# Attention and gated FFN layer pipelined over 16 sequences: v's products and the Gelus moved within the body, matmuls that nobody reads left out

### What is the reference?

```python
B, N, C, H, D, HID = 16, 512, 128, 16, 8, 512

def attn(x):
    q, k, v = moveaxis((x @ qkv_w + qkv_b).reshape(B, N, 3, H, D), 2, 0)      # after moving: b h n d
    a = softmax(einsum('bhnd,bhmd->bhnm', q, k) * D ** -0.5, axis=-1)
    return einsum('bhnm,bhmd->bnhd', a, v).reshape(B, N, C) @ proj_w + proj_b

def tlin(x, w, s):                          # ternary weights, one scale for each output
    return einsum('bsi,oi->bso', x, w) * s

def ffn(x):
    h = silu(tlin(x, w1_w, w1_s)) * tlin(x, w2_w, w2_s)    # 128 -> 512
    h = gelu(tlin(h, h1_w, h1_s))                          # 512 -> 512, first layer
    h = gelu(tlin(h, h2_w, h2_s))                          # 512 -> 512, second layer
    return tlin(h, w3_w, w3_s)                             # 512 -> 128

x = x + layernorm(attn(layernorm(x)))
out = x + layernorm(ffn(layernorm(x)))
```

### What does the change do?

The six-matmul groups of `stay_busy` go, both of them. The products of v move from steps 31 to 34 of body b-1 to steps 0 and 1 of body b, with the copy of v and its placing by GpSimd. The second hidden layer is spread over steps 4 to 33 in place of 4 to 29, and its blocks are emptied into a buffer of their own, `pre2`. The Gelu after the second layer moves from step 34 to step 55, the Gelu after the first writes `gated`; the third block of the first hidden layer is done in two steps in place of eight, and all blocks end at step 59 in place of 63. The gates are emptied one step later. `o_group` gets two halves with a semaphore each, and `y_post` and `proj_out` are no longer parts of `o_chan`. Not shown are the names of semaphores, the waits of the first three bodies, where matmuls that nobody reads remain, and the counts that follow the move of v.

```diff
@@ -29,16 +29,16 @@
 FILLS = (
-    [("w3", -3, "act", 1), ("w3T", -3, "dve", 1), ("h2_0", -2, "act", 0), ("xT", 1, "act", 1), ("max1", 0, "act", 1),
-     ("h2_1", -2, "act", 0), ("q", 1, "act", 1), ("proj", -1, "act", 1), ("projT", -1, "act", 1), ("h2_2", -2, "act", 0),
-     ("k", 1, "act", 1), ("max2", 0, "act", 1), ("h2_3", -2, "act", 0), ("x2T", -1, "act", 0), ("v", 1, "dve", 1)]
+    [("v", 0, "dve", 0), ("w3", -3, "act", 1), ("w3T", -3, "dve", 1), ("xT", 1, "act", 1), ("max1", 0, "act", 1), ("h2_0", -2, "act", 0),
+     ("q", 1, "act", 1), ("proj", -1, "act", 1), ("projT", -1, "act", 1), ("h2_1", -2, "act", 0),
+     ("k", 1, "act", 1), ("max2", 0, "act", 1), ("h2_2", -2, "act", 0), ("x2T", -1, "act", 1), ("h2_3", -2, "act", 0)]
     + [(f"{n}{o}", -1, e, bank) for o in range(HC) for n, e, bank in (("gate", "act", 1), ("up", "dve", 0))]
-    + [("max3", 0, "act", 1), ("h1_0", -1, "act", 0), ("h1_1", -1, "act", 0), ("max0", 1, "act", 1),
-       ("h1_2", -1, "act", 0), ("h1_3", -1, "act", 0)]
+    + [("max3", 0, "act", 1), ("h1_0", -1, "act", 0), ("h1_1", -1, "act", 1), ("h1_2", -1, "act", 0),
+       ("max0", 1, "act", 0), ("h1_3", -1, "act", 1)]
 )
-H2_STEPS = [(0, 4, 4), (1, 8, 4), (2, 12, 8), (3, 20, 10)]
-H1_STEPS = [(0, 44, 4), (1, 48, 4), (2, 52, 8), (3, 60, 4)]
+H2_STEPS = [(0, 4, 8), (1, 12, 8), (2, 20, 8), (3, 28, 6)]
+H1_STEPS = [(0, 44, 4), (1, 48, 6), (2, 54, 2), (3, 56, 4)]
@@ -119,6 +119,7 @@
         pre = sb("pre", [P, HC, N])
+        pre2 = sb("pre2", [P, HC, N])
         gated = sb("gated", [P, HC, N])
@@ -148,14 +149,14 @@
         max_split = sb("max_split", [P, 2, NT, MROWS, 4])
-        o_group = sb("o_group", [P, N])
+        o_group = sb("o_group", [P, 2, N])
         o_chan = sb("o_chan", [P, 2, N])
...
-        y_post = o_chan[:, 0, :].rearrange("p (k c) -> p k c", c=C)
+        y_post = sb("y_post", [P, NT, C])
         mid_norm = y_post
-        proj_out = o_chan[:, 1, :]
+        proj_out = sb("proj_out", [P, N])
         ffn_out = turned
@@ -328,28 +329,27 @@
-                wait_apart(sp, (o_emptied, 4 * j + g + 1), (o_scaled, j),
-                           *([(emptied["act"], fill_count(j, "x2T", "act"))] if valid(j - 1) else []))
+                wait_apart(sp, (o_emptied, 4 * j + g + 1), (oT_split, j))
                 for i in range(4):
                     h = 4 * g + i
-                    sp.dma_start(o_chan[D * h:D * h + D], o_group[32 * i:32 * i + 2 * D, :]).then_inc(o_moved, 16)
+                    sp.dma_start(o_chan[D * h:D * h + D], o_group[32 * i:32 * i + 2 * D, g % 2, :]).then_inc(o_moved[g % 2], 16)
...
                 move_max(b, 1)
-                move_max(b, 2)
                 if valid(b + 2) and (not isinstance(b, int) or b + 2 >= 1):
...
                     sp.dma_start(x_in[:], xr[b + 2]).then_inc(x_in_loaded, 16)
+                if valid(b - 3):
+                    wait_apart(sp, (out_added, b - 2))
+                    sp.dma_start(outr[b - 3], y_out[:]).then_inc(out_stored, 16)
+                move_o(b, 0)
+                move_max(b, 2)
                 if valid(b):
...
                     sp.dma_start(x_res[:], xr[b]).then_inc(x_res_loaded, 16)
-                if valid(b - 3):
-                    wait_apart(sp, (out_added, b - 2))
-                    sp.dma_start(outr[b - 3], y_out[:]).then_inc(out_stored, 16)
                 move_kq(b + 1, 0)
-                move_o(b, 0)
                 move_o(b, 1)
@@ -437,6 +445,13 @@
             def fill(b, u):
+                if u in (0, 1) and valid(b):
+                    bank = begin(b, "v") if u == 0 else fill_ps[:, bank_of("v"), :]
+                    for k in (2 * u, 2 * u + 1):
+                        last = split_product(bank[:, P * k:P * k + P],
+                                             [(lambda u: xT[:, u, P * k:P * k + P], lambda v: qkvp[:, v, 2 * C:3 * C])])
+                    if u == 1:
+                        last.then_inc(fill_done, 1)
                 if u == 5 and valid(b - 3):
@@ -463,26 +478,17 @@
                     turn(b, "projT", lambda k: proj_out[:, P * k:P * k + P])
-                if 4 <= u < 30 and valid(b - 2):
-                    if u < 6:
-                        wait(pe, hid_hi_done, 6 * (b - 2) + u + 1)
-                    if u in (6, 7):
-                        wait(pe, hid_lo_dve, 3 * (b - 2) + u - 4)
-                    if u == 7:
+                if 4 <= u < 34 and valid(b - 2):
+                    if u in (4, 7):
+                        wait(pe, hid_hi_done, 6 * (b - 2) + 5 + (u - 4) // 3)
+                    if u == 9:
+                        wait(pe, hid_lo_dve, 3 * (b - 2) + 3)
+                    if u == 11:
                         wait(pe, hid_lo_pool, 5 * (b - 2) + 5)
                     hidden(b, "h2", h2T, hid_a, H2_STEPS, u)
-                if 31 <= u < 35 and valid(b + 1):
-                    k = u - 31
-                    bank = begin(b, "v") if k == 0 else fill_ps[:, bank_of("v"), :]
-                    last = split_product(bank[:, P * k:P * k + P],
-                                         [(lambda u: xT[:, u, P * k:P * k + P], lambda v: qkvp[:, v, 2 * C:3 * C])])
-                    if k == NT - 1:
-                        last.then_inc(fill_done, 1)
                 if u == 32 and valid(b - 1):
...
                     turn(b, "x2T", lambda k: mid_norm[:, k, :])
-                if u == 34 and valid(b - 1):
-                    stay_busy(b, "up0", 6)
                 if 35 <= u < 43 and valid(b - 1):
@@ -492,7 +498,7 @@
                     last.then_inc(fill_done, 1)
-                if u >= 44 and valid(b - 1):
+                if u >= 44 and any(c[1] <= u < c[1] + c[2] for c in H1_STEPS) and valid(b - 1):
                     if u < 47:
@@ -510,8 +516,6 @@
                         last.then_inc(fill_done, 1)
-                if u == 3 and valid(b - 2):
-                    stay_busy(b, "h2_0", 6)
                 if isinstance(b, int):
@@ -591,16 +595,16 @@
                 act.wait_ge(pv_done, 16 * j + 4 * g + 4)
-                wait(act, o_moved, 64 * (4 * j + g))
-                nc.scalar.activation(o_group[:], o_ps[:], ACT.Identity).then_inc(o_emptied, 1)
-            def gelu(last):
+                wait(act, o_moved[g % 2], 64 * (2 * j + g // 2))
+                nc.scalar.activation(o_group[:, g % 2, :], o_ps[:], ACT.Identity).then_inc(o_emptied, 1)
+            def gelu(last, dst, src):
                 act.wait_ge(emptied["act"], last)
                 for half in (slice(0, 2), slice(2, 4)):
-                    nc.scalar.activation(acts[:, half, :], pre[:, half, :], ACT.Gelu).then_inc(gelu_done, 1)
+                    nc.scalar.activation(dst[:, half, :], src[:, half, :], ACT.Gelu).then_inc(gelu_done, 1)
             def empty_h2(b, o):
-                empty(b, f"h2_{o}", pre[:, o, :], scale=sh2[:, o:o + 1])
+                empty(b, f"h2_{o}", pre2[:, o, :], scale=sh2[:, o:o + 1])
@@ -617,9 +621,7 @@
-                    if valid(b - 3):
-                        wait(act, last_lo_done, 2 * (b - 2))
-                    gelu(fill_count(b - 1, "h1_3", "act"))
+                    gelu(fill_count(b - 1, "h1_3", "act"), gated, pre)
                 if u == 3 and valid(b - 3):
@@ -627,7 +629,10 @@
                     empty_o(b, (u - 20) // 16)
-                if u == 7 and valid(b - 2):
+                if u == 11 and valid(b - 2):
+                    if valid(b - 3):
+                        wait(act, gelu_done, 4 * (b - 2))
                     empty_h2(b, 0)
@@ -642,22 +647,19 @@
                 if u == 18 and valid(b - 1):
-                    empty(b, "projT", o_chan[:, 0, :])
-                if u in (11, 19, 29) and valid(b - 2):
-                    empty_h2(b, {11: 1, 19: 2, 29: 3}[u])
+                    empty(b, "projT", y_post.rearrange("p k c -> p (k c)"))
                 if u == 24 and valid(b + 1):
...
                     empty(b, "x2T", turned[:])
-                if u == 34 and valid(b - 2):
-                    gelu(fill_count(b, "h2_3", "act"))
-                if u in (34, 37, 39, 41) and valid(b - 1):
-                    o = (u - 34) // 2
-                    if u == 34 and valid(b - 2):
-                        wait(act, gelu_done, 4 * (b - 1))
+                if u in (19, 27, 33) and valid(b - 2):
+                    empty_h2(b, {19: 1, 27: 2, 33: 3}[u])
+                if u in (35, 37, 39, 41) and valid(b - 1):
+                    o = (u - 35) // 2
+                    if u == 35 and valid(b - 2):
+                        wait(act, gelu_done, 4 * (b - 2) + 2)
                     empty(b, f"gate{o}", pre[:, o, :], scale=s1[:, o:o + 1])
@@ -665,13 +667,18 @@
                     nc.scalar.activation(pre[:, o, :], pre[:, o, :], ACT.Tanh, scale=0.5).then_inc(tanh_done, 1)
-                if u in (44, 46) and valid(b - 2):
-                    half = (u - 44) // 2
+                if u == 55 and valid(b - 2):
+                    if valid(b - 3):
```

(66 more changed lines are left out.)

### What did one profiled run look like?

The page is one execution under the profiler, slowest core; times in us unless marked ns, Lnnn a source line. Parts: engine busy times, 40 slices in busy tenths (PEclk is TensorE's granted clock), DMA queues, the critical chain, the costliest instruction groups (busy, mean ns, idle before and its releaser), DMA issues.

```text
span 1492.4 us, 25465 instructions
## 1 busy us (share of the span) xinstructions
PE 1392.2 (93%) x7474; PEld 705.1 (47%) x7474; DVE 1091.3 (73%) x1887; ACT 1007.2 (67%) x1686; POOL 498.4 (33%) x633
## 2 busy tenths in 40 slices
PE   7989999999999999999999999999999999999785
PEld 4444444544445454544445454444545454444453
DVE  4768768786878778687977878697877868684431
ACT  0656677777777778677677777677777867767332
POOL 3112224243334424233433414333442333332223
PEclk9999999999999999999999999999999999998977
DMA  5031202112120312112120312212031211200000
GB/s 134 13 58 28 46 16 52 22 44 34 37 34 14 61 18 51 27 36 40 28 40 15 59 20 44 31 36 35 13 61 18 50 29 31 39 19 11 12 0 15
DMA packets 54325, 51.17 MB, mean 34 GB/s; under 512 B 10232, under 2 KB 36216, under 8 KB 54264
## 3 DMA queue, kind: packets, MB, share of 16 engines
q1 hardware_dynamic: 54272, 50.50, 17.8%
HBM read 11.61 MB, written 4.19 MB: 11 GB/s over the span
## 4 chain that ended last, share of the span: by engine, by line
PE 60%; DVE 20%; ACT 8%; issue 7%; SPq 3%; POOL 1%; DMA 1%; DVEq 0%; ACTq 0%; POOLq 0%
PE fill_ps L420 26%; PE o_ps L561 12%; PE sT_ps L529 10%; DVE maxes L834 9%; PE s_ps L548 3%; DVE gated L807 3%; PE fill_ps L436 2%; DVE o_chan L714 2%; ACT acts L600 2%; ACT probs L686 2%; PE fill_ps L380 2%; PE fill_ps L493 2%; PE fill_ps L457 2%; DVE gated L800 2%; PE fill_ps L386 1%
## 5 line engine op out<-in xcount | busy, mean ns | idle before, releaser
L834 DVE TENSOR_REDUCE maxes<-s_ps 128x2 f32<-128x1024 f32 x506 | 615.1, 1216 | 262.8 <-PE s_ps L548 261.7
L686 ACT ACTIVATE probs<-sT_ps 128x512 f32<-128x512 f32 x1024 | 556.9, 598 | 291.5 <-PE sT_ps L529 289.5
L529 PE MATMUL sT_ps<-q_rows,k_rows 26*128 26x512 f32 x1024 | 276.6, 497 | 12.2 <-ACT probs L686 9.1
L561 PE MATMUL o_ps<-probs,v_cols 128*16 128x512 f32 x2048 | 274.5, 608 | 1.6 <-ACT o_group L595 1.6
L548 PE MATMUL s_ps<-k_rows,q_rows 24*128 24x512 f32 x1012 | 253.2, 496 | 12.4 <-DVE maxes L834 9.6
L529 PEld LDWEIGHTS sT_ps<-q_rows,k_rows 26*128 26x128 f32 x1024 | 103.1, 182 | 335.5 <-issue 190.6
L420 PE MATMUL fill_ps<-hid_a,h1T 128*128 128x512 f32 x768 | 232.8, 431 | 26.3 <-DVE hid_a L721 15.2
L420 PE MATMUL fill_ps<-hid_a,h2T 128*128 128x512 f32 x768 | 229.1, 417 | 5.2 <-ACT pre L588 4.7
L420 PEld LDWEIGHTS fill_ps<-hid_a,h1T 128*128 128x128 f32 x768 | 135.3, 195 | 92.9 <-issue 51.1
L420 PEld LDWEIGHTS fill_ps<-hid_a,h2T 128*128 128x128 f32 x768 | 132.5, 190 | 50.6 <-issue 23.4
L588 ACT ACTIVATE pre<-fill_ps,sh 128x512 f32<-128x512 f32 x128 | 88.2, 689 | 89.0 <-PE fill_ps L420 87.6
(11 more groups left out here) (102 smaller groups left out, 1640.2 us busy)
## 6 DMA issues: line engine op xcount, KB each, us to landing
q_rows<-q_split SPq DMA_DIRECT2D x256, 48.0 KB
k_rows<-k_split SPq DMA_DIRECT2D x256, 48.0 KB
o_chan<-o_group SPq DMA_DIRECT2D x256, 32.0 KB
x_in<-in_L_attn_x SPq DMA_DIRECT2D x16, 256.0 KB, 2.9
x_res<-in_L_attn_x SPq DMA_DIRECT2D x16, 256.0 KB, 3.1
out_x<-y_out SPq DMA_DIRECT2D x16, 256.0 KB, 3.1
q_rows<-max_rows SPq DMA_DIRECT2D x128, 8.0 KB
gated<-in_L_ffn_h_w SPq DMA_DIRECT2D x1, 1024.0 KB, 7.9
```

What stands on the lines that cost most here:

```text
L529: nc.tensor.matmul(sT_ps[:, sT_bank(u), :], k_rows[strip, g, P * kt:P * kt + P], q_rows[strip, g, :], start=True, stop=True).then_inc(sT_d ...
L561: last = nc.tensor.matmul(o_ps[32 * i:32 * i + 2 * D, :], v_cols[:, kt, 4 * g + i, :], probs[:, t % 2, i, :], start=(kt == 0), stop=(kt == 3))
L686: nc.scalar.activation(probs[:, t % 2, i, :], sT_ps[:, sT_bank(u), :], ACT.Exp, scale=SCALE).then_inc(exp_done, 1)
L834: nc.vector.reduce_max(maxes[:, g % 2, qt, i:i + 2], banks, AX.X).then_inc(max_done, 1)
```

### How fast was the old version?

| | us |
|---|---|
| median of 3 runs | 1492.69 (1489.32 to 1494.11) |
| profiled execution, its own time | 1494.39 |
| profiled execution, span | 1492.4 |

### Did it help?

New time over old: 1.0162, so slower.

| | before | changed kernel |
|---|---|---|
| median, us | 1493.4 (1489.32 to 1494.25) | 1516.37 (1512.87 to 1522.82) |
| ratio to before | 1 | 1.0162, 95% interval 1.0131 to 1.0192 |
| profiled execution, span | 1492.4 | 1521.0 |
| mean granted clock of TensorE | 0.975 | 0.946 |

What follows compares the result with a forecast made beforehand. The prediction took TensorE (PE) to bound the steady bodies. Of 3.1 us a body offered, about 2.1 would stay, 16 x 2.1 = 34 us off the 1493.4 us before, so 1459 us, range 1436 to 1484.

Steps and rivals of the forecast that it cites:

- term for the clock: Steady bodies: TensorE read at full clock in one 80 us stretch, busy for 77.33 us; no clock loss was sized.
- Removing two groups of 1.59 and 1.52 us offers 3.1 us a body, of which 2.1 stay: Unread matmuls in each body, on the path setting the end: ceiling 50 us over 16 bodies, 34 us expected.
- The other moves shift waits of fractions of a microsecond: Gelus out of step 34 and two halves of o_group: claimed to shift waits of only fractions of a microsecond.
- About 1 us of the group ahead of the gates returns as waiting: Before the first gate: x2T's chain gets no shorter, so about 1 us of the group's 1.59 us returns.
- At the head of the body nearly all 1.52 us stay won, as v's products replace the group: Body's head: needed work replaces the group and the second layer asks for operands later, keeping nearly all 1.52 us.
- The strongest way to end slower: no fill is left behind step 59, and TensorE waits for exponentials, 5 us a body: Steps 55 to 59 crowded by Gelus, copies and exponentials: +30 us, 1523 us; chance of slower 0.13.

### Why was the prediction wrong?

The prediction was 1459 us, faster, by taking away unread matmuls; measured were 1516.37 us, 1.6% slower.

**The main cause.** The changed kernel is slower because the clock of TensorE falls behind four steps that the change left nearly empty. The pipeline runs in bodies of 64 steps each. The change ends the first hidden layer at step 59 of a body, so steps 60 to 63 hold nothing for TensorE but attention's small products. In a body that loses the clock it is busy there for 2.64 of 3.30 us, with waits of 0.45 us for ScalarE and 0.21 us for VectorE, and right behind it the granted clock goes from 2.4 to 1.2 GHz for about 10.2 us. Bodies of 85.05 us become 88.7 us, in the last six of 13 steady bodies in full and in four of the others in part. With the layer's last block spread over steps 56 to 63, nothing added and nothing taken away, these falls went and the kernel took 1492.52 us, the time of before. With eight unread matmuls a body added in those four steps they went too, and the kernel took 1507.27 us, 9.1 us less than without them. The thin steps alone are not enough for a fall: three steady bodies in a row have the same order, with TensorE busy for 2.64 of 3.31 us there, and no fall, and with the two removed groups put back it came less often. What decides between these bodies is open.

The step of the prediction that failed here: it had no term for the clock, read 1.00 in one window and carried it over. Over 13 steady bodies about 22 us of the loss are clock. Most of the rest of the distance between 1459 and 1516 us is the gain that did not come: at full clock a body took 85.05 us where it had taken 84.56, and the forecast had it 2.1 us shorter.

The Trainium skill (TensorE: Matmul & The Clock Gate, "A second HAM failure mode: psum-queue depth-cycling") tells of a kernel whose short idles between groups of matmuls were enough for the clock to go back and forth. This case's trace agrees in so far as the longest idle in the four steps ahead of the fall is 0.45 us; whether these idles or the smallness of the products counts, no run separates.

**"Removing two groups of 1.59 and 1.52 us offers 3.1 us a body, of which 2.1 stay."** This step failed. Busy time in an engine's own order was taken for time on the path. With only the two groups taken away from the kernel before, a body took 86.08 us where one with as long a stretch at half clock had taken 86.06: nothing stayed. TensorE waited in their place, 1.38 us for exponentials that ScalarE held back behind a Gelu, and 1.56 us ahead of the first gate for VectorE's copy of v, whose bank the gate takes. That run also lost the clock at both places, and took 1521.75 us. In the changed order a third stayed: with the groups put back into the changed kernel a body at full clock took 86.18 us, without them 85.05, so 1.13 of 3.1 us were won.

**"The other moves shift waits of fractions of a microsecond."** This failed too, and it outweighs the gain. With the groups put back, a body of the changed order has as many matmuls as one of the kernel before and takes 86.18 us at full clock for 84.56: the moves cost 1.62 us a body. Some of it is lost in steps 56 to 63. The windows of these steps, before and changed (the length; busy time of TensorE, of its weight loads, of VectorE, ScalarE and GpSimd; the clock):

```profile
693.84:703.40 9.56, 9.51 (x58) 4.54 (x54) 5.83 (x8) 6.31 (x11) 0.00 (x0) 1.00 0.10 19
707.15:717.11 9.96, 8.66 (x54) 3.94 (x50) 4.55 (x4) 9.60 (x15) 4.71 (x2) 1.00 0.02 3
```

ScalarE, to which the second layer's Gelu and the copies behind it have moved, is busy for 9.60 of 9.96 us there, and TensorE's idle time grew from 0.05 to 1.30 us although it has less to do. How much of this is the Gelu's move alone, no run separates. Where the Gelu left, the move helped: steps 36 to 39 took 6.55 us before and 5.12 now.

**"About 1 us of the group ahead of the gates returns as waiting."** Right as to size: in the changed kernel the first gate waits 0.40 us for ScalarE and 0.55 us for the low part that GpSimd forms, 0.95 together. With the groups put back steps 34 and 35 took 4.13 us, without them 3.58, so 0.55 of the 1.59 us stayed.

**"At the head of the body nearly all 1.52 us stay won, as v's products replace the group."** Wrong: with 0.55 of the 1.13 us won ahead of the gates, some 0.6 us are left for the head. What TensorE gains in the first steps it loses in steps 8 to 15, where VectorE is full in both kernels. The windows, before and changed, in the columns above:

```profile
715.85:726.02 10.17, 10.17 (x65) 5.40 (x61) 10.08 (x19) 6.56 (x12) 2.46 (x2) 1.00 0.02 5
728.83:739.73 10.90, 10.19 (x59) 4.73 (x55) 10.77 (x20) 6.80 (x12) 2.62 (x3) 1.00 0.11 32
```

VectorE is busy for 10.08 of 10.17 us and for 10.77 of 10.90. Measured from the start of its body, the changed kernel comes to step 8 after 11.72 us where it was 12.45, and leaves step 15 after 22.62 us as before: the 0.73 us won are gone. A copy of 0.69 us by VectorE, which ended just ahead of step 8 before, now stands behind it.

**"The strongest way to end slower: no fill is left behind step 59, and TensorE waits for exponentials, 5 us a body."** The place was right and the mechanism was not. TensorE's idle time in steps 56 to 63 grew by 1.25 us; what cost 3.7 us a body was the clock that fell behind them. That its sum, 1523 us, lies near the measured 1516.37 is chance.

### What carries over to other kernels?

Before unread matmuls are taken out, ask what TensorE would do in their place: where it would wait for another engine they cost nothing, and they may be what holds the clock. After a change of order look at the granted clock by body, and at what stands ahead of each fall; filling the thin stretch with work that is there anyway (1492.52 us) was cheaper here than adding any (1507.27 us). To price a change that both removes work and moves it, put the removed work back alone: the body at full clock then tells what the moves cost. A stretch in which VectorE is full for ten microseconds on end does not get shorter by work that TensorE gives up there.

### What did the runs show of the hardware?

- A stretch of 3.3 us without an idle time above 0.45 us, but with small products only, was followed by 10.2 us at 1.2 GHz, and six matmuls of 128 columns took 1.54 us there where the same six take 0.89 us at 2.4 GHz.
- The fall recurs with the bodies: from body 9 on each one has it at the same step, and the bodies last 88.7 us; in bodies 6 to 8, with the same order of work, there was none at all. What decides between the two is open.
- A Gelu among exponentials costs ScalarE two loads of its table of 1.28 us each beside 2.01 us of work, so 4.57 us in which no exponential is made. The Trainium skill (ScalarE: Activation LUTs, "What ACT_TABLE_LOAD costs") puts every change of set at about 1283 ns for the load and about 1380 ns for a drain, 2.66 us in all. The load of 1.28 us agrees; of such a drain the changed kernel's trace shows nothing: the load runs from 704.57 to 705.85 us, 0.02 us behind the exponentials, and the Gelu starts at 705.86, so that by the measurement a change takes 1.28 us.
